# Moving one value projection of a perceiver kernel from step 3 to step 5 of the slot

## The chip, the cores and the metric

The kernel runs on one core of a Trainium2 chip. Its time is the device time of the whole program in microseconds. TensorE (PE), VectorE (DVE), ScalarE (ACT), GpSimd (POOL) and the sync engine (SP, which issues the transfers) each run their own list of instructions in the order in which it is written, and meet through semaphores.

## The reference

There are 16 batches of 64 query tokens, 256 wide, and for each batch 1601 context tokens, 256 wide. The part around the change is a cross-attention with 16 heads of 16 columns and a temperature that the scores themselves set:

```python
Q, K, V = linear(layernorm(x)), linear(ctx), linear(ctx)      # 16 heads of 16
qk = einsum('bhqd,bhkd->bhqk', Q, K); scores = qk / sqrt(16)
feats = [mean(scores), mean(max(scores)), mean(var(softmax(scores)))]
hidden = gelu(gelu(feats @ w1.T + b1) @ w2.T + b2)
t = exp(clip(hidden @ w3.T + b3))
x = x + linear(softmax(qk / (2 t)) @ V)
```

A gated state-space block (layer norm, a convolution of three taps, tanh and sigmoid gates, a scan, two projections) and a feed-forward block with activations and weights rounded to FP4 come after it. The kernel calls these two the tail.

## The kernel before

The work of one batch is spread over **slots** of 32 **steps**. `run` (L248) writes 20 slots, for b = -1 to 19. In slot b, TensorE computes the first scores of batch b (`scores`, L639, two units in each even step, 32 in all: 4 chunks of 400 keys by 8 head pairs), from which ScalarE takes exponentials (`exp1`, L903) and VectorE the maxima (`maxima`, L1173) and the sums (`sums`, L1182). The second pass over batch b-1, with its temperature, is `scores2` (L659), `exp2` (L912) and `values` (L683). It begins in step 14 and ends in step 11 of the next slot, with nothing of `scores2` in steps 4 and 5 (`S2_IDLE`, L76). Keys and values of a batch are projected from seven context blocks of 256 tokens: `PJ_PLAN` (L67) says in which step which block is projected. ("k", 4, 0) is the key projection of block 4 for this slot's batch, ("v", 4, 0) its value projection, and a last number of 1 means the next batch.

Three facts of the order matter. All projections go through one PSUM bank, `pjp`. A projection (12 matmuls, L605 for keys and L612 for values) waits until the one before it in the plan has been copied out of the bank (`pj_free`, L595), and that copy is an ACTIVATE of ScalarE one step later (`project`, L862; L882 for keys, L869 for values). In ScalarE's step the copy stands behind `exp2` and `exp1`.

Within the step, TensorE takes `scores`, `scores2`, `temperature` of an even step and `values` first, then the projection, then `temperature` of an odd step, then the tail. `scores` of unit u needs the exponential of unit u-3 (three PSUM banks, L648). ScalarE does `exp1` of a unit one step after its number, VectorE its maximum in the step of its number.

The temperature of batch b-1 is worked out in the first ten steps of slot b: `statistics` of VectorE in steps 1, 3, 8 and 10 (`STATS_AT`, L79), and three small matmuls of `temperature` (L617) in steps 5, 6 and 7 (`MLP_AT`, L80; L631, L634, L636) with a GELU between them (`gelu`, L886): the first at the end of ScalarE's step 5, the second at the start of its step 6. GELU and exp use different function tables, so that each such stretch has a table load ahead of the first GELU and another ahead of the next exponential.

```python
                need(pe, pj_free, use - 1 if s.b == -1 else use)      # PE, a projection
                if step in plan:
                    project(s, *plan[step])
                if step % 2 == 1 and step in MLP_AT and s.has(1, B):
                    temperature(s, MLP_AT[step])
                    if s_.has(0, B - 1):                               # ScalarE
                        exp1(s_, u)
                    s_, at = s.unit(step, 1)
                    if at in uses:
                        project(s_, *uses[at])
```

Of the kernel before, what the change touches and what calls it, by code (L numbers as in the profile page):

```python
# [58 lines left out]
def unit1(u):  # L59
# [4 lines left out]

PJ_PLAN = [(1, ("k", 4, 0)), (3, ("v", 4, 0)), (7, ("k", 5, 0)), (9, ("v", 5, 0)), (11, ("k", 6, 0)),  # L67
           (12, ("v", 6, 0)), (13, ("m",)), (17, ("k", 0, 1)), (19, ("v", 0, 1)), (21, ("k", 1, 1)), (23, ("v", 1, 1)),
           (25, ("k", 2, 1)), (27, ("v", 2, 1)), (29, ("k", 3, 1)), (31, ("v", 3, 1))]
N_M = sum(w[0] == "m" for _, w in PJ_PLAN)  # L70
N_OLD = sum(w[0] != "m" and w[-1] == 0 for _, w in PJ_PLAN)
N_NEW = len(PJ_PLAN) - N_M - N_OLD

# [60 lines left out]
class Slot:  # L134
# [91 lines left out]
    def plan(self):  # L226

        got = []
        for step, what in PJ_PLAN:
            if what[0] == "m":  # L230
# [1255 lines left out]
```

## Time and profile before

| | us |
|---|---|
| median of 3 runs | 1270.26 (1270.15 to 1270.69) |
| the profiled execution, its own time | 1270.26 |
| its span, first to last instruction | 1268.0 |
| around the span | 2.26 |
| PE busy | 1154.9 (91%) |
| DVE busy | 823.7 (65%) |
| ACT busy | 767.9 (61%) |
| POOL busy | 403.4 (32%) |
| mean granted clock of TensorE | 0.863 |

A busy share counts the time in which an instruction of the engine is under way. Matmuls overlap and their ends are modelled, so 91% doesn't say that TensorE ran at its peak. The granted clock is 1.00 where TensorE has its full 2.4 GHz and 0.50 where it has 1.2 GHz. In rows of a timeline, instructions that follow each other are merged, the first number is the start in us from the span's start and the second how long the group took.

### The profile page before, as it was taken

How to read it: one execution, taken by the hardware profiler on the slowest of the kernel's cores; microseconds unless marked ns; L12 is line 12 of the kernel's file. 1: busy time of each engine (PE TensorE's matmuls, PEld its weight loads, DVE VectorE, ACT ScalarE, POOL GpSimd, SP SyncE). 2: the span in 40 equal slices, each digit the busy share in tenths (PEclk: the TensorE clock that was granted, in tenths of full speed). 3: DMA queues.
4: the chain of work that ended last, by engine and by line, in shares of the span. 5: the costliest groups of instructions: out<-in, count | busy, mean ns of one | idle time of the engine just before them, and what ended most of it. 6: DMA issues, size and time to landing. Idle time of an engine off the chain costs nothing.

```text
span 1268.0 us, 39200 instructions
## 1 busy us (share of the span) xinstructions
PE 1154.9 (91%) x14964; PEld 931.3 (73%) x14964; DVE 823.7 (65%) x2124; ACT 767.9 (61%) x1547; POOL 403.4 (32%) x416
## 2 busy tenths in 40 slices
PE   3778899999999999999999999999999999999935
PEld 2545687878777877788887878788878878776622
DVE  4457666666767776777667766777677776762232
ACT  2434586757667775777667756777577766662310
POOL 2366351313234313432333323431343233201210
PEclk9857698969789998999799979998899979985855
DMA  4600110101010101010111111020101000000000
GB/s 126 193 19 26 30 28 15 56 22 35 16 38 11 52 10 43 20 43 19 35 28 34 28 27 35 5 59 3 47 14 44 18 18 3 6 7 1 2 5 4
DMA packets 46812, 38.85 MB, mean 31 GB/s; under 512 B 14576, under 2 KB 46000, under 8 KB 46640
## 3 DMA queue, kind: packets, MB, share of 16 engines
q1 hardware_dynamic: 46640, 36.41, 10.5%
q8 instruction: 125, 2.05, 0.7%
q14 instruction: 47, 0.39, 0.1%
HBM read 34.30 MB, written 2.10 MB: 29 GB/s over the span
## 4 chain that ended last, share of the span: by engine, by line
PE 69%; DVE 16%; issue 6%; ACT 4%; DMA 2%; POOL 1%; SPq 1%; DVEq 0%; ACTq 0%; POOLq 0%
PE s1p L651 13%; PE s2p L677 12%; PE pjp L612 11%; PE pjp L605 10%; PE pvp L694 8%; DVE est L1185 4%; DVE negm L1179 3%; PE tlp L808 2%; PE tlp L790 2%; PE tlp L784 2%; PE s2p L667 1%; PE tlp L751 1%; PE tlp L771 1%; ACT ering L909 1%; PE tlp L729 1%
## 5 line engine op out<-in xcount | busy, mean ns | idle before, releaser
L1179 DVE TENSOR_REDUCE negm<-s1p 128x1 f32<-128x400 f32 (+1 forms) x512 | 289.3, 565 | 172.3 <-PE s1p L651 167.2
L909 ACT ACTIVATE ering<-s1p,negm 128x400 f32<-128x400 f32 (+1 forms) x512 | 305.5, 597 | 135.0 <-DVE negm L1179 131.5
L918 ACT ACTIVATE pring<-s2p 128x512 f32<-128x512 f32 (+1 forms) x448 | 251.8, 566 | 154.9 <-PE s2p L677 154.7
L651 PE MATMUL s1p<-kt,qbd 32*128 32x400 f32 (+1 forms) x1024 | 303.7, 595 | 11.2 <-ACT ering L909 8.9
L1185 DVE BATCH_NORM_STATS2 est<-ering 128x6 f32<-128x400 f32 (+1 forms) x512 | 290.2, 567 | 29.8 <-ACT ering L909 29.8
L677 PE MATMUL s2p<-q2bd,kt 32*128 32x128 f32 (+1 forms) x3328 | 253.2, 285 | 0.0
L677 PEld LDWEIGHTS s2p<-q2bd,kt 32*128 32x128 f32 (+1 forms) x3328 | 241.8, 196 | 7.5
L605 PE MATMUL pjp<-cr,wkv 128*128 128x256 f32 (+1 forms) x1344 | 215.3, 317 | 24.5 <-DVE vt L1151 18.9
L605 PEld LDWEIGHTS pjp<-cr,wkv 128*128 128x128 f32 x1344 | 192.6, 219 | 41.4 <-issue 27.0
L1083 POOL TENSOR_TENSOR cr<-stage,cr 128x512 fp32r<-128x512 f32 (+1 forms) x112 | 132.1, 1180 | 246.2 <-ACT cr L900 246.1
L612 PE MATMUL pjp<-wkv,cr 128*128 128x256 f32 (+1 forms) x1200 | 188.9, 310 | 13.4 <-ACT kt L882 13.2
L612 PEld LDWEIGHTS pjp<-wkv,cr 128*128 128x128 f32 (+1 forms) x1200 | 163.9, 203 | 31.8 <-ACT kt L882 21.2
L651 PEld LDWEIGHTS s1p<-kt,qbd 32*128 32x128 f32 x1024 | 100.3, 200 | 75.0 <-ACT ering L909 35.1
L694 PE MATMUL pvp<-pring,vt 128*32 128x64 f32 x6656 | 148.7, 231 | 0.2
L1069 POOL TENSOR_TENSOR ksum<-ksum,kt 128x512 f32<-128x512 f32 (+1 forms) x80 | 82.8, 1035 | 203.4 <-ACT kt L882 203.4
L694 PEld LDWEIGHTS pvp<-pring,vt 128*32 128x32 f32 x6656 | 110.0, 115 | 48.8 <-issue 24.8
L667 PE MATMUL s2p<-shrow,ones_r 32*128 32x512 f32 (+1 forms) x448 | 132.8, 501 | 5.5 <-ACT pring L918 4.6
L882 ACT ACTIVATE kt<-pjp 128x512 f32<-128x512 f32 (+1 forms) x112 | 62.2, 556 | 37.1 <-PE pjp L605 35.2
L1178 DVE COPY feat<-s1p 128x2 f32<-128x2 f32 x128 | 19.7, 154 | 91.0 <-PE s1p L651 90.4
L869 ACT ACTIVATE vt<-pjp 128x512 f32<-128x512 f32 (+1 forms) x108 | 61.2, 567 | 25.0 <-PE pjp L612 19.1
L900 ACT ACTIVATE cr<-stage 128x512 fp32r<-128x512 f32 (+1 forms) x112 | 65.3, 583 | 9.7 <-DMA stage<-in_ctx 9.7
L667 PEld LDWEIGHTS s2p<-shrow,ones_r 32*128 32x128 f32 (+1 forms) x448 | 50.4, 184 | 26.1 <-ACT pring L918 16.8
(186 smaller groups left out, 1017.2 us busy)
## 6 DMA issues: line engine op xcount, KB each, us to landing
stage<-in_ctx SPq DMA_DIRECT2D x96, 256.0 KB, 2.9
qbd<-q_dram SPq DMA_DIRECT2D x128, 8.0 KB, 1.6
stage<-in_ctx SPq DMA_DIRECT2D x16, 65.0 KB, 2.7
vt<-in_x SPq DMA_DIRECT2D x1, 1024.0 KB, 6.4
q_dram<-late SPq DMA_DIRECT2D x1, 1024.0 KB, 4.5
late<-in_x SPq DMA_DIRECT2D x8, 128.0 KB, 3.0
out_y<-late SPq DMA_DIRECT2D x8, 128.0 KB, 1.7
late<-in_gate SPq DMA_DIRECT2D x1, 768.0 KB, 4.8
```

The lines of the kernel that those rows point to most:

```text
L605: mm = nc.tensor.matmul(bank[:, 2 * P * g:2 * P * g + n], wkv[:, 0, wp, d, P * g:P * g + P], c[:, cp, d, 0:n], start=(cp + wp + d == 0), s ...
L612: mm = nc.tensor.matmul(bank[0:m, D * j:D * j + D], c[:, cp, d, P * j:P * j + m], wkv[:, 1, wp, d, :], start=(cp + wp + d == 0), stop=((cp ...
L651: nc.tensor.matmul(s1p[u % 3][:, 0:w], qbd[s.par][rows, g, :], kt[s.par][rows, g, lo:lo + w], start=True, stop=True).then_inc(s1_full, 1)
L667: nc.tensor.matmul(s2p[v % 2][0:ms[0], 0:DB * P * n], ones_r[rows, 0:ms[0]], shrow[rows, :, :].unsqueeze(1).to_broadcast([RT, n, DB, P]), ...
L677: mm = nc.tensor.matmul(s2p[v % 2][0:ms[i], at:at + P], kt[1 - s.par][rows, g, lo:lo + ms[i]], q2bd[1 - s.par][rows, g, :], start=False, s ...
L694: mm = nc.tensor.matmul(pvp[32 * q:32 * q + 32, SQ * r:SQ * r + SQ], vhead(1 - s.par, k + i, ms[i], g, r, j), pring[0:ms[i], v % NPR, at:a ...
L909: nc.scalar.activation(ering[:, u % 3, 0:w], s1p[u % 3][:, 0:w], ACT.Exp, bias=negm[s.par][:, p, c:c + 1]).then_inc(s1_exp, 1)
L918: nc.scalar.activation(pring[0:m, v % NPR, 0:n], s2p[v % 2][0:m, 0:n], ACT.Exp).then_inc(s2_exp, 1)
L1069: nc.gpsimd.tensor_tensor(ksum[:, :, 0:m], was, k[:, :, 2 * P * w:2 * P * w + m], ALU.add).then_inc(ks_part, 1)
L1083: nc.gpsimd.tensor_tensor(c[:, 1, :, 0:n], stage[:, w, :, 0:n], c[:, 0, :, 0:n].bitcast(F32), ALU.subtract).then_inc(ctx_lo, 1)
L1179: nc.vector.tensor_reduce(negm[s.par][:, p, ch:ch + 1], s1p[u % 3][:, 0:w], AX.X, ALU.max, negate=True).then_inc(s1_max, 1)
L1185: nc.vector.bn_stats(est[:, p, ch, :], ering[:, u % 3, 0:CH[ch][1]]).then_inc(s1_sum, 1)
```

## The change

One entry of the plan of projections moves two steps later, from step 3 to step 5. Nothing else is edited. The number of projections and their order stay as they are. In slots 0 to 15, TensorE's 12 matmuls for block 4's values stand in step 5, ahead of the first matmul of the temperature, instead of in step 3. ScalarE's copy of their result stands in step 6 instead of step 4, behind `exp1` of that step.

```diff
-PJ_PLAN = [(1, ("k", 4, 0)), (3, ("v", 4, 0)), (7, ("k", 5, 0)), (9, ("v", 5, 0)), (11, ("k", 6, 0)),
+PJ_PLAN = [(1, ("k", 4, 0)), (5, ("v", 4, 0)), (7, ("k", 5, 0)), (9, ("v", 5, 0)), (11, ("k", 6, 0)),
            (12, ("v", 6, 0)), (13, ("m",)), (17, ("k", 0, 1)), (19, ("v", 0, 1)), (21, ("k", 1, 1)), (23, ("v", 1, 1)),
            (25, ("k", 2, 1)), (27, ("v", 2, 1)), (29, ("k", 3, 1)), (31, ("v", 3, 1))]
```

## Rows read from the trace of the kernel before

**Rows 1.** The page's first line, and the granted clock of the core.
```profile
span 1268.0 us, 39200 instructions
...
core 0: 1268.0 us, clock 0.863
```

**Rows 2.** Instructions grouped by line: count | busy, mean ns of one | idle before.
```profile
L909 ACT ACT_TABLE_LOAD x15 | 19.2, 1283 | 0.3
...
L1069 POOL TENSOR_TENSOR ksum<-ksum,kt 128x512 f32<-128x512 f32 (+1 forms) x80 | 82.8, 1035 | 203.4 <-ACT kt L882 203.4
```

**Rows 3.** Timeline of TensorE's matmuls, steps 3 to 10 of one slot.
```profile
529.40 1.68 PE L612 MATMUL pjp<-wkv,cr 128*128 128x256 f32 x12
531.01 0.94 PE L651 MATMUL s1p<-kt,qbd 32*128 32x400 f32 x4
...
532.92 0.49 PE L631 MATMUL tlp<-fm,w1m 128*64 128x16 f32 x6 [0.39 <-DVE fm L1225]
533.34 1.09 PE L651 MATMUL s1p<-kt,qbd 32*128 32x400 f32 x3
...
535.42 0.39 PE L634 MATMUL tlp<-hid,w2s 64*128 64x16 f32 x2 [0.18 <-ACT hid L888]
535.74 1.65 PE L605 MATMUL pjp<-cr,wkv 128*128 128x256 f32 x12
537.32 0.39 PE L636 MATMUL tlp<-hid,w3b 64*128 64x16 f32 x2
538.07 1.57 PE L651 MATMUL s1p<-kt,qbd 32*128 32x400 f32 x3 [0.36 <-ACT ering L909]
...
540.91 2.93 PE L612 MATMUL pjp<-wkv,cr 128*128 128x256 f32 x12
543.77 0.73 PE L651 MATMUL s1p<-kt,qbd 32*128 32x400 f32 x2
```

**Rows 4.** Timeline of ScalarE in the same slot.
```profile
529.57 0.60 ACT L909 ACTIVATE ering<-s1p,negm 128x400 f32<-128x400 f32 x1
530.06 0.59 ACT L918 ACTIVATE pring<-s2p 128x512 f32<-128x512 f32 x1
...
531.11 0.60 ACT L869 ACTIVATE vt<-pjp 128x512 f32<-128x512 f32 x1
...
535.85 0.27 ACT L888 ACTIVATE hid<-tlp,cols 64x16 f32<-64x16 f32 x1 [0.48 <-PE tlp L634]
536.13 1.28 ACT L909 ACT_TABLE_LOAD   x1
537.43 0.59 ACT L909 ACTIVATE ering<-s1p,negm 128x400 f32<-128x400 f32 x1
537.92 0.59 ACT L918 ACTIVATE pring<-s2p 128x512 f32<-128x512 f32 x1
```

**Rows 5.** Timeline of TensorE's matmuls, steps 5 to 10 of the next slot.
```profile
597.99 0.49 PE L631 MATMUL tlp<-fm,w1m 128*64 128x16 f32 x6 [1.07 <-DVE fm L1225]
598.41 1.73 PE L651 MATMUL s1p<-kt,qbd 32*128 32x400 f32 x3
...
602.08 2.93 PE L605 MATMUL pjp<-cr,wkv 128*128 128x256 f32 x12
604.94 0.61 PE L636 MATMUL tlp<-hid,w3b 64*128 64x16 f32 x2
605.47 0.60 PE L651 MATMUL s1p<-kt,qbd 32*128 32x400 f32 x2
...
607.15 1.68 PE L612 MATMUL pjp<-wkv,cr 128*128 128x256 f32 x12
608.77 1.09 PE L651 MATMUL s1p<-kt,qbd 32*128 32x400 f32 x3
```

**Rows 6.** Stretches: us, busy us of each engine, PEclk, DMA share, GB/s.
```profile
520.00:590.00 70.00, 67.96 (x1055) 56.95 (x1050) 53.27 (x142) 51.31 (x106) 26.55 (x27) 0.98 0.11 29
590.00:660.00 70.00, 68.43 (x872) 55.72 (x870) 48.06 (x121) 44.87 (x91) 20.20 (x23) 0.85 0.11 28
```

## The prediction

> **What bounds the kernel now.** I read the page first. One core, a span of 1268.0 us and a mean granted clock of 0.863 [rows 1]. The chain of waits at the end of the page is mostly TensorE, so what matters is where TensorE stands still, and at which clock it runs. The profiled execution took 1270.26 us, which is also the median, so its span plus 2.26 us is the measured time, and every difference below is added to 1270.26.
>
> Then I read the timelines of TensorE and ScalarE over the steps that the edit touches, for two slots that follow each other. They stand for the fifteen slots (b = 1 to 15) that have both a block-4 value projection and a temperature: the exp table is loaded again exactly 15 times [rows 2], once in each. Slot 0 has the projection and no temperature, slot 16 the temperature and no such projection.
>
> In both slots the reader should follow three things. First, the temperature's first matmul (L631) waits for VectorE's statistics, 0.39 us in one slot and 1.07 us in the other [rows 3, 5]. So there is a gap in step 5, and the edit puts work into it. Second, after the temperature's second matmul (L634, over at 535.81) ScalarE does the second GELU (535.85), loads the exp table (1.28 us) and only then does the exponential that ends at 538.02 [rows 4]. TensorE fills that time with the key projection of block 5 (535.74) and the third small matmul, and waits only 0.36 us for that exponential [rows 3]. Third, the projection of step 3 was copied out at 531.11 [rows 4], long before block 5's key projection wanted the bank.
>
> **The part that looks like a gain.** Step 3 loses 12 matmuls, 1.61 us from the projection's start to the next scores (529.40 to 531.01) [rows 3]. What then stands first in TensorE's list is the pair of scores of step 4. The second of the pair needs the exponential that started at 529.57 and ended at 530.17; `values` behind it needs the one that ended at 530.65 [rows 4]. Neither depends on the moved projection, so TensorE now waits there, where the projection hid the wait. The second scores matmul starts near 530.2 and takes 0.5 (half of the 0.94 for the pair); `values` starts near 530.7 and takes 0.6 (531.01 to 532.53, where the gap of 0.39 begins, less the 0.94 of the scores), the projection 1.6. That ends at 532.9, and the small matmul starts then, where it started at 532.92 [rows 3]. The end of VectorE's statistics doesn't move either, since it hangs on maxima and exponentials of step 3. In the other slot the gap of 1.07 us is filled and a like one opens in step 4. So the front of the slot gains nothing: I cost it at 0, with bounds of -0.4 (the gap of rows 3, if the wait in step 4 is shorter than I think) and +0.3.
>
> **The part that costs.** ScalarE's copy of the moved result goes from step 4, where ScalarE was idle after it, to step 6, behind the second GELU, the table load and the exponential of unit 5. Instructions of ScalarE follow each other at 0.49 us here (537.43, 537.92) and take 0.60 [rows 4]. So the copy would start at 537.92 and end at 538.52. Block 5's key projection needs that bank and comes next on TensorE. It starts near 538.57 instead of 535.74, 2.83 us later. Queued behind it are the temperature's third matmul and the scores of step 8, so nothing covers the wait.
>
> Against that, the waits that TensorE had behind the table load disappear, because ScalarE goes on with its exponentials while the projection runs. I add the head of the slot from the scores of step 6 to those of step 10. Before: 10.43 us (533.34 to 543.77) and 10.36 us (598.41 to 608.77) [rows 3, 5]. The pieces without a wait and at the full clock: step 6 with the second small matmul 2.40 (533.34 to 535.74), the key projection 1.58, the small matmul 0.39 [rows 3], step 8 1.68 (605.47 to 607.15), the value projection of step 9 1.62 (607.15 to 608.77) [rows 5]. Together 7.67. With the wait of 2.83 that is 10.50, only 0.07 and 0.14 us more than before. The kernel before uses the same time in another way: it has less waiting, but one of its blocks runs at the half clock (2.93 us for 12 matmuls instead of 1.65 or 1.68: L612 in rows 3, L605 in rows 5).
>
> So the clock decides. Waits of about 1 us in all came before the fall in each slot (0.36 us and the gaps until 540.91 in the one, 1.07 us in the other) [rows 3, 5]. After the change there is one uninterrupted wait of 2.8 us right ahead of the key projection. I take it that the clock falls there in every slot. Prices: the key projection low costs 1.28 (604.94 less 602.08 is 2.86, against 1.58), the small matmul behind it 0.14 (0.53 against 0.39) [rows 3, 5]; together with the 0.07 or 0.14 above, 1.5 us a slot. If the low level lasts over the value projection too, 1.24 more (543.77 less 540.91 is 2.86, against 1.62): 2.8 us. The sum over 15 slots is 22.5 us at the one and 42 us at the other. Rows 5 show a low stretch over seven microseconds long, rows 3 a short one, so I take the middle, 31 us: 1301.
>
> The Trainium skill, in "TensorE: Matmul & The Clock Gate", Part 1, says that for modelling the penalty of the ramp is under 1% of a typical kernel's span. By that rule the terms of the clock would be left out and the heads would come out equal, so that the change would do nothing. The mean clock of 0.863 [rows 1] is 27% of the span at the half level, and the row decides.
>
> Nothing else moves. The edit issues no transfer. The key sums of GpSimd, which wait for the copies of key blocks, come some 2.8 us later, but GpSimd idles 203.4 us in total ahead of 80 of them [rows 2], and their result is needed only from unit 24.
>
> **Rivals.** (a) The low stretch spreads: the scores of step 6 run low too, 3.67 us (598.41 to 602.08) against 2.40 [rows 3, 5]. That is 1.27 more a slot, 4.0 in all, 61 us, 1331. For it: every slot now has the longer wait. Against: the gap of step 5 is filled just ahead. (b) No more low time than before. The wait and the disappearing waits balance, +0.1 us a slot, 1272, no change. For it: the head has 7.67 us of work in either order. Against: a single wait longer than any in the rows. (c) Faster, by the clock alone. Stretches of 70 us alternate between a mean clock of 0.98 and 0.85 [rows 6]. The difference of 0.13 is worth at most 9 us in such a stretch if TensorE bounds all of it, 64 us over seven. With no gap ahead of step 6, the weak stretches could come up to the strong ones. It decides once more than 4.4 us a pair of slots is won back (31 us over seven pairs), half of that bound; at three quarters of it (48 us) the time is 1253. Against: the gap doesn't vanish, it moves to step 4, and a larger one is added.
>
> **How the numbers follow.** One or two low blocks a slot, the forecast: 0.80, with 1301 and its own range 1285 to 1316. (a) 0.08. (b) 0.06, of which a part ends barely slower. (c) 0.06. A measurement of this kernel can tell about 0.2% (2.5 us). The range of 1283 to 1317 leaves out (b) and (c), most of (a) and a little of the forecast's edges. Faster 0.06, same 0.05, slower 0.89.
>
> **What would show it.** In the profile after: a wait of TensorE of some 2.8 us ahead of L605 in step 7, put down to ACT vt L869, 15 times (40 us in all, where before it is not there); L631 without its wait on VectorE, and a new wait of about 0.5 to 1 us on ScalarE in step 4; the L869 copy behind the exponential that follows the table load; L605 at 2.9 us for its 12 matmuls; a mean clock below 0.863. I am wrong if that wait is there and the heads still take 10.4 us (then it is (b), and the clock was not hurt), or if the waits later in the slot shrink by more than I have counted.

## The result, and the profile after

| | us |
|---|---|
| before, median of 4 runs | 1270.20 (1265.66 to 1270.69) |
| after, median of 4 runs | 1311.09 (1310.67 to 1316.09) |
| ratio after to before | 1.0339 (95% interval 1.0305 to 1.0373) |
| profiled execution after, its own time | 1311.66 (span 1309.4) |

The change makes the kernel 41 us slower. The forecast was 1301 with a range of 1283 to 1317. The profiled executions differ by as much: spans of 1268.0 and 1309.4 us. The ratios of this document leave out, for each kernel, the runs over 1.5% above its fastest, so that where the fastest run of the kernel before is near 1250 us, as in the experiments, they lie above the ratio of the medians. This is the page's head after, with the busy line of TensorE, and the core's granted clock ([rows 1] before).

```profile
span 1309.4 us, 39200 instructions
...
PE 1155.3 (88%) x14964; PEld 928.9 (71%) x14964; DVE 822.0 (63%) x2124; ACT 768.2 (59%) x1547; POOL 403.0 (31%) x416
...
core 0: 1309.4 us, clock 0.861
```

TensorE is busy for as long as before (1155.3 against 1154.9 us), so its idle time grew by 41 us, as much as the span. That doesn't say that the clock cost nothing: the busy time is made up differently, as the heads below show. The mean clock is the same to 0.002. The waits of TensorE say where it stood (us in total, times, longest), the first line before, the second after:

```profile
PE pjp L605 <- ACT vt L869: 1.9, 1, 1.9
```

```profile
PE pjp L605 <- ACT vt L869: 45.7, 16, 3.6
```

L605 is the key projection, L869 ScalarE's copy of the value projection. The one of 3.6 us lies outside the fifteen slots; the others take 2.75 or 2.83 us each, in all 15. The timeline of TensorE in one slot, steps 4 to 9, answers to [rows 3]:

```profile
550.42 1.79 PE L651 MATMUL s1p<-kt,qbd 32*128 32x400 f32 x4
...
552.72 1.68 PE L612 MATMUL pjp<-wkv,cr 128*128 128x256 f32 x12
554.33 0.52 PE L631 MATMUL tlp<-fm,w1m 128*64 128x16 f32 x6
554.78 0.70 PE L651 MATMUL s1p<-kt,qbd 32*128 32x400 f32 x2
...
556.47 0.39 PE L634 MATMUL tlp<-hid,w2s 64*128 64x16 f32 x2 [0.19 <-ACT hid L888]
559.69 2.93 PE L605 MATMUL pjp<-cr,wkv 128*128 128x256 f32 x12 [2.83 <-ACT vt L869]
562.54 0.61 PE L636 MATMUL tlp<-hid,w3b 64*128 64x16 f32 x2
563.08 1.03 PE L651 MATMUL s1p<-kt,qbd 32*128 32x400 f32 x2
...
564.71 1.08 PE L694 MATMUL pvp<-pring,vt 128*32 128x64 f32 x32
565.72 2.50 PE L612 MATMUL pjp<-wkv,cr 128*128 128x256 f32 x10
```

The moved projection (552.72) now runs up to the temperature's first matmul (L631), which waits for nothing. Then comes the hole: nothing between 556.86 and 559.69. Behind it the groups run at the half clock: the key projection takes 2.93 as in [rows 5], `values` 1.08 (at the full clock it takes 0.65), and the value projection at 565.72 is slow again (the window of this view ends inside it, and the next scores start at 568.58). ScalarE in the same slot, which answers to [rows 4]:

```profile
556.90 0.27 ACT L888 ACTIVATE hid<-tlp,cols 64x16 f32<-64x16 f32 x1 [0.48 <-PE tlp L634]
557.18 1.28 ACT L909 ACT_TABLE_LOAD   x1
558.48 0.59 ACT L909 ACTIVATE ering<-s1p,negm 128x400 f32<-128x400 f32 x1
558.97 0.59 ACT L869 ACTIVATE vt<-pjp 128x512 f32<-128x512 f32 x1
...
562.65 0.60 ACT L882 ACTIVATE kt<-pjp 128x512 f32<-128x512 f32 x1 [1.15 <-PE pjp L605]
566.25 0.21 ACT L985 ACTIVATE lt<-lt 128x16 f32<-128x16 f32 x1 [3.00 <-DVE lt L1234]
```

GELU, load, exponential, copy, and 0.13 us after the copy's end the key projection starts. The granted clock of this head, in four stretches (length, busy us of each engine, PEclk, DMA share, GB/s):

```profile
556.90:559.60 2.70, 0.00 (x0) 0.00 (x0) 1.66 (x4) 2.67 (x5) 2.54 (x3) 0.89 0.00 0
559.70:563.00 3.30, 3.30 (x14) 3.08 (x14) 0.00 (x0) 2.15 (x5) 0.93 (x1) 0.50 0.02 5
563.10:565.70 2.60, 2.60 (x47) 1.76 (x46) 0.89 (x2) 0.15 (x1) 1.18 (x1) 0.50 0.00 0
565.80:568.50 2.70, 2.70 (x12) 2.56 (x12) 1.36 (x5) 1.96 (x6) 0.47 (x1) 0.50 0.00 0
```

The first is the wait: TensorE did nothing, and the clock fell toward its end. The 9 us behind it all run at 1.2 GHz. In 13 of the 15 slots the clock fell between 0.5 and 2.7 us after the start of the wait. In the second and third slot it was low already, since 5.3 and 8.6 us before the wait.

Taking the head of each of the 15 slots as the prediction did, from the scores of step 6 to those of step 10, gives 10.40 us on average before (9.04 to 11.82) and 13.24 after (11.21 to 14.70). That is 2.84 us a slot, 42.5 us in all. The 14 stretches between the heads come to 806.6 us before and 804.6 after. So the growth of the heads is the whole loss on balance.

The low clock moved as well. At 1.2 GHz the 15 heads spent 82 us before and 139 after, the 14 stretches between them 109 and 87, the whole span 348 and 365. About 22 of the 139 us fall into the waits themselves. And between the heads two things cancel: there is less low time, and the front of each slot got longer. These are the front of the slot shown before (from the moved projection to the scores of step 6) and after (from the scores of step 4, with the projection in step 5, to those of step 6), both at the full clock:

```profile
529.40:533.34 3.94, 3.55 (x60) 2.69 (x54) 3.73 (x14) 2.46 (x6) 0.45 (x1) 1.00 0.00 0
```

```profile
550.42:554.78 4.36, 4.36 (x60) 2.98 (x54) 4.15 (x15) 2.28 (x5) 0.48 (x1) 1.00 0.00 0
```

It took 0.42 us longer here, 0.30 to 0.60 us longer in twelve slots, and 1.4 to 2.9 us longer in the first three, where a part of it ran low.

### The profile page after: what moved, and what is told of

Its sections match the earlier page's. It is cut to its first block, busy times and chain, and to the rows that moved or that the text cites. A ratio compares the mean times of both kernels' runs of the same rounds, so it can differ in the third digit from the quotient of the medians.

```text
span 1309.4 us, 39200 instructions
## 1 busy us (share of the span) xinstructions
PE 1155.3 (88%) x14964; PEld 928.9 (71%) x14964; DVE 822.0 (63%) x2124; ACT 768.2 (59%) x1547; POOL 403.0 (31%) x416
## 3 DMA queue, kind: packets, MB, share of 16 engines
q1 hardware_dynamic: 46640, 36.41, 10.2%
q8 instruction: 125, 2.05, 0.6%
## 4 chain that ended last, share of the span: by engine, by line
PE 65%; DVE 16%; issue 9%; ACT 5%; POOL 2%; DMA 1%; SPq 1%; DVEq 0%; ACTq 0%; POOLq 0%
PE pjp L605 11%; PE pjp L612 11%; PE s2p L677 10%; PE s1p L651 10%; PE pvp L694 7%; DVE est L1185 4%; DVE negm L1179 3%; PE tlp L808 2%; PE tlp L790 2%; PE tlp L784 2%; PE s2p L667 1%; PE tlp L751 1%; PE tlp L771 1%; DVE feat L1202 1%; ACT ering L909 1%
## 5 line engine op out<-in xcount | busy, mean ns | idle before, releaser
L605 PE MATMUL pjp<-cr,wkv 128*128 128x256 f32 (+1 forms) x1344 | 219.4, 321 | 70.6 <-ACT vt L869 45.7
L605 PEld LDWEIGHTS pjp<-cr,wkv 128*128 128x128 f32 x1344 | 196.1, 223 | 87.8 <-issue 58.5
L677 PE MATMUL s2p<-q2bd,kt 32*128 32x128 f32 (+1 forms) x3328 | 249.7, 284 | 0.0
L612 PE MATMUL pjp<-wkv,cr 128*128 128x256 f32 (+1 forms) x1200 | 191.8, 314 | 11.7 <-ACT kt L882 11.4
L612 PEld LDWEIGHTS pjp<-wkv,cr 128*128 128x128 f32 (+1 forms) x1200 | 167.3, 208 | 30.2 <-ACT kt L882 17.7
L667 PE MATMUL s2p<-shrow,ones_r 32*128 32x512 f32 (+1 forms) x448 | 127.3, 503 | 5.9 <-ACT pring L918 4.6
L869 ACT ACTIVATE vt<-pjp 128x512 f32<-128x512 f32 (+1 forms) x108 | 61.0, 565 | 19.0 <-PE pjp L612 14.3
L900 ACT ACTIVATE cr<-stage 128x512 fp32r<-128x512 f32 (+1 forms) x112 | 65.3, 583 | 10.2 <-DMA stage<-in_ctx 10.2
```

The costliest lines, as they stand in the source:

```text
L605: mm = nc.tensor.matmul(bank[:, 2 * P * g:2 * P * g + n], wkv[:, 0, wp, d, P * g:P * g + P], c[:, cp, d, 0:n], start=(cp + wp + d == 0), s ...
L612: mm = nc.tensor.matmul(bank[0:m, D * j:D * j + D], c[:, cp, d, P * j:P * j + m], wkv[:, 1, wp, d, :], start=(cp + wp + d == 0), stop=((cp ...
L667: nc.tensor.matmul(s2p[v % 2][0:ms[0], 0:DB * P * n], ones_r[rows, 0:ms[0]], shrow[rows, :, :].unsqueeze(1).to_broadcast([RT, n, DB, P]), ...
L677: mm = nc.tensor.matmul(s2p[v % 2][0:ms[i], at:at + P], kt[1 - s.par][rows, g, lo:lo + ms[i]], q2bd[1 - s.par][rows, g, :], start=False, s ...
```

## The experiments

Each kernel ran beside the kernel before on one chip, in three sets on three chips. The kernel before itself ranged from 1248.41 to 1272.38 us in them, with medians of 1269.08, 1268.17 and 1268.99. I give both the medians and the ratios.

**The projection in step 4.** One number of the plan.

```diff
-PJ_PLAN = [(1, ("k", 4, 0)), (5, ("v", 4, 0)), ...
+PJ_PLAN = [(1, ("k", 4, 0)), (4, ("v", 4, 0)), ...
```

> The value projection of block 4 goes to step 4 instead of step 5. TensorE's list is then instruction for instruction that of the changed kernel (the projection behind the values of step 4, ahead of the temperature's first matmul), and only ScalarE's copy of the result comes earlier: in step 5, ahead of the first GELU and both table loads. If the copy behind the table load is the whole cost, the 2.83 us wait ahead of the key projection is gone in all 15 slots, the wait on VectorE ahead of L631 stays filled, and the time is 1262 to 1273 us. If the cost is on TensorE's side (the projection ahead of the temperature's first matmul, or the wait that it uncovered in step 4), the time stays at 1300 to 1311 us.

Measured: 1264.23 us (1261.90 to 1266.84) beside 1269.08 of before; ratio 1.0088 (1.0036 to 1.0140), while the ratio of the medians is 0.996. Either way the 41 us are gone. The order of instructions on TensorE, VectorE, GpSimd and SP is the same as in the changed kernel; only ScalarE's differs. TensorE first, then ScalarE, in one slot:

```profile
529.89 1.68 PE L612 MATMUL pjp<-wkv,cr 128*128 128x256 f32 x12
531.50 0.52 PE L631 MATMUL tlp<-fm,w1m 128*64 128x16 f32 x6
...
534.12 0.39 PE L634 MATMUL tlp<-hid,w2s 64*128 64x16 f32 x2 [0.67 <-ACT hid L888]
534.45 1.65 PE L605 MATMUL pjp<-cr,wkv 128*128 128x256 f32 x12
536.03 0.39 PE L636 MATMUL tlp<-hid,w3b 64*128 64x16 f32 x2
536.78 1.57 PE L651 MATMUL s1p<-kt,qbd 32*128 32x400 f32 x3 [0.37 <-ACT ering L909]
```

```profile
531.90 0.59 ACT L869 ACTIVATE vt<-pjp 128x512 f32<-128x512 f32 x1
532.51 1.28 ACT L888 ACT_TABLE_LOAD   x1
```

The copy ends at 532.49, ahead of both loads, and pushes the first GELU back (a wait of 0.67 us instead of 0.18 [rows 3]). The key projection starts on time and at the full clock. So TensorE's new order costs nothing on balance. That rules out the rival that the projection is harmful ahead of the temperature.

**The copy alone.** The projection stays in step 3, its copy goes to step 6.

```diff
-                    if at in uses:
+                    if at in uses and at != 3:
                         project(s_, *uses[at])
+                    if at == 5 and 3 in uses:
+                        project(s_, *uses[3])
```

> The projection stays in step 3 as in the kernel before, and only ScalarE's copy of it moves, from step 4 to step 6 behind the exponential that follows the table load: one half of the change alone. If the copy is the cause: a wait of 2.8 us ahead of L605 in step 7, 15 times, and 1303 to 1318 us, with the wait ahead of L631 (0.4 to 1.1 us) back as well. If TensorE's order is the cause: 1268 to 1272 us.

Measured: 1318.44 us (1314.27 to 1318.92), 0.4 above what I had written; ratio 1.0513 (1.0461 to 1.0565); by the medians 49 us above before. The waits:

```profile
PE pjp L605 <- ACT vt L869: 46.2, 17, 3.6
...
PE tlp L631 <- DVE fm L1227: 8.9, 10, 1.6
```

One half of the change alone brings the whole loss, and the old wait of the temperature (8.9 us) besides. Fifteen of the 17 waits are the ones of step 7, 2.75 or 2.83 us each. The filled gap of the full change was worth at most the few us between this and 1311 to 1314.

**The wait filled with matmuls.** Eleven matmuls, not the nine of the expectation. The trace has two records for each of them (x22).

```diff
+                    if step == 7 and s.has(1, B - 1):
+                        for k in range(11):
+                            nc.tensor.matmul(pvp[:, 2 * P:3 * P], ident[:, :], ident[:, :],
+                                             start=(s.b == 1 and k == 0), stop=True, skip_group_check=True)
                     if step in plan:
                         project(s, *plan[step])
```

> The changed kernel with nine matmuls added that nobody reads (identity times identity, 128 columns, into the unused half of the bank of the values), ahead of the key projection of step 7 in the 15 slots. They run while TensorE would wait for the copy, so that it waits as long in time but isn't idle. If the low clock behind the wait is what costs, as my head sum of 10.5 us at the high clock has it, the key projection takes 1.6 us instead of 2.86 and step 8 1.7 instead of 2.6, and the time falls to 1270 to 1285 us. If the wait itself costs, whatever the clock, it stays at 1305 to 1315 us, and if the added matmuls delay anything, it is above that.

Measured: 1271.39 us (1265.45 to 1278.82) beside 1269.08; ratio 1.0148 (1.0066 to 1.0230), clock 0.905. One slot:

```profile
604.35 0.39 PE L634 MATMUL tlp<-hid,w2s 64*128 64x16 f32 x2 [0.18 <-ACT hid L891]
604.67 2.72 PE L834 MATMUL pvp<-ident 128*128 128x128 f32 x22
607.57 1.64 PE L605 MATMUL pjp<-cr,wkv 128*128 128x256 f32 x12 [0.18 <-ACT vt L872]
609.14 0.39 PE L636 MATMUL tlp<-hid,w3b 64*128 64x16 f32 x2
609.46 0.60 PE L651 MATMUL s1p<-kt,qbd 32*128 32x400 f32 x2
...
610.92 1.68 PE L612 MATMUL pjp<-wkv,cr 128*128 128x256 f32 x12
612.53 0.99 PE L651 MATMUL s1p<-kt,qbd 32*128 32x400 f32 x3
```

From the end of L634 to the key projection it still takes 2.83 us (604.74 to 607.57), all but 0.18 of it useless work, and the head still shrinks to 10.0 us on average. The key projection takes 1.64, step 8 1.46 (609.46 to 610.92), the value projection 1.61.

**The same, with nine and with five, beside the changed kernel.**

```diff
-                        for k in range(11):
+                        for k in range(9):      # and range(5)
```

> The changed kernel itself, on the same chip as the two runs after it. 1308 to 1317 us, 15 waits of 2.75 to 2.83 us ahead of the key projection of step 7.

> The changed kernel with nine added matmuls in the wait (the run before had eleven, although its note said nine). If the low clock is what the wait costs, nearly the same as with eleven: 1262 to 1275 us, and a mean granted clock near 0.90. If the eleven helped in some other way, or hurt where they ran at the low clock, 1250 to 1262 or above 1280 us.

> The same with five added matmuls at the start of the wait, so that about half of it (1.4 us) stays idle. If the clock is lost in proportion to the idle time, half of the 41 us comes back: about 1290 us. If an idle stretch of 1.4 us is as bad as one of 2.8 us (in the run with tanh, 1.40 us was enough to have the key projection at 2.92 us), it stays above 1300 us; if it takes more than 1.4 us for the clock to fall, 1262 to 1275 us as with nine.

| on one chip | median us | range | clock | mean head |
|---|---|---|---|---|
| before | 1268.99 | 1250.23 to 1272.38 | | |
| changed | 1314.49 | 1312.88 to 1318.54 | 0.860 | 13.01 |
| with nine | 1275.69 | 1269.05 to 1283.69 | 0.908 | 9.80 |
| with five | 1290.55 | 1288.14 to 1300.71 | 0.875 | 10.25 |

Clock and head are those of the profiled executions, which took 1313.23, 1269.05 and 1300.71 us: the fastest of its kernel with nine, the slowest with five. The other executions had clocks of 0.852 to 0.861, 0.888 to 0.904 and 0.887 to 0.891.

Ratios to before: 1.0365 (1.0340 to 1.0389), 1.0057 (1.0034 to 1.0079), 1.0157 (1.0140 to 1.0174). Nine useless matmuls a slot take 38.8 us off (1275.69, 0.7 above my range). Five take off 23.9, a bit over half, near the proportional case. But not in the way I had written. In eleven slots the remaining wait was 1.44 or 1.52 us, and in ten of them the key projection stayed at the full clock, as in the slot below. In the other four the added matmuls ran low and left 0.32 or 0.40 us.

```profile
553.82 1.38 PE L834 MATMUL pvp<-ident 128*128 128x128 f32 x10
556.72 1.68 PE L605 MATMUL pjp<-cr,wkv 128*128 128x256 f32 x12 [1.52 <-ACT vt L872]
```

Its heads are short (10.25), and the stretches between them long, 59.9 us on average against 58.0 in the changed kernel's profile on this chip. Two things stand in them: 141 us at 1.2 GHz against 99, and three waits of TensorE of 2.45 to 2.50 us for which the trace names no releaser ("issue") and which the changed kernel doesn't have. This is the first:

```profile
538.62 0.79 PE L651 MATMUL s1p<-kt,qbd 32*128 32x400 f32 x2 [2.45 <-issue]
```

Where these waits come from stays open. So the 23.9 us are not the clean price of half a wait.

**GELU replaced by tanh, before and after.** Tanh shares the table with exp, so the loads vanish (one is left of the 32 of the kernel before); the temperature comes out different.

```diff
-                nc.scalar.activation(hid[:, n, :], tlp[0:DH, 0:H], ACT.Gelu,
+                nc.scalar.activation(hid[:, n, :], tlp[0:DH, 0:H], ACT.Tanh,
```

> The kernel before with tanh in place of GELU in the two small activations of the temperature (so its temperature is another one). Tanh stands in the exp table, so that both table loads of each slot go. It is the base for the next run. No wait ahead of the key projection of step 7; the heads of the slots lose the 0.36 us wait behind the load: 1245 to 1270 us.

> The changed kernel with the same tanh. If the copy waits behind GELU, load and exponential in turn, the wait ahead of the key projection shrinks by the 1.28 us of the load, from 2.83 to about 1.5 us, and the time is 5 to 25 us above that of the kernel before with tanh (less waiting and a clock that falls for less long). If the cost of the change had nothing to do with what stands ahead of the copy on ScalarE, the distance stays at 41 us.

Measured: 1268.08 us (1256.81 to 1278.60) and 1293.76 (1284.44 to 1295.60), beside 1268.17 of before; ratios 0.9981 (0.9952 to 1.0010) and 1.0182 (1.0144 to 1.0221). Between the two the change costs 25.7 us instead of 41. One slot after, with tanh:

```profile
475.79 0.39 PE L634 MATMUL tlp<-hid,w2s 64*128 64x16 f32 x2
477.58 2.92 PE L605 MATMUL pjp<-cr,wkv 128*128 128x256 f32 x12 [1.40 <-ACT vt L869]
```

The wait falls from 2.83 to 1.40 us. The load of 1.28 is nearly all of that difference. So the copy waits behind exactly what stands ahead of it on ScalarE. Here 1.40 us of idling was followed by a projection at the half clock, which in the slot with five added matmuls it wasn't after 1.52. In all 15 slots with tanh the key projection took longer than its 1.58 at the full clock (1.9 to 2.9). The upper end of my 25 was passed by 0.7 us. The loads themselves are worth nothing to the kernel before: without them its median doesn't move. Its heads do get shorter, 8.67 us instead of 10.40, but the stretches between them grow from 57.6 to 59.0 us, with 131 us at 1.2 GHz instead of 109.

The Trainium skill, in "ScalarE: Activation LUTs", section "What ACT_TABLE_LOAD costs", puts a switch of table sets at some 1283 ns of load and 1380 ns of drain, 2.66 us. The load agrees (1.28). A drain ahead of it or behind isn't seen here: GELU ends at 557.17, the load runs 557.18 to 558.46, the exponential starts at 558.48.

**Step 4 again, and with its other waits filled.** The second adds seven matmuls to each slot where TensorE still waits: one in step 3, two ahead of the temperature's second matmul, one behind its third, and three ahead of the tail's state projection.

```diff
+            def spare(n, first=False):
+                for k in range(n):
+                    nc.tensor.matmul(pvp[:, 2 * P:3 * P], ident[:, :], ident[:, :], start=(first and k == 0),
+                                     stop=True, skip_group_check=True)
...
+                    if s.has(1, B - 1) and step == 3:
+                        spare(1, s.b == 1)
...
+                            if s.has(1, B - 1):
+                                spare(2)
                             temperature(s, MLP_AT[step])
...
+                        if step == 7 and s.has(1, B - 1):
+                            spare(1)
...
                 elif pos == T_AT["state"]:
+                    if now.has(3, B - 1):
+                        spare(3)
```

> The projection in step 4 once more, with more rounds, since the kernel before ranged from 1248 to 1271 us in the last call. If filling the gap ahead of the temperature is worth anything, the ratio to the kernel before is 0.990 to 0.998; if the gap only moves, 0.998 to 1.002.

> The projection in step 4, and matmuls that nobody reads in the waits that are left: one in step 3, two ahead of the temperature's second matmul, one behind its third, three ahead of the state projection of the tail. If idle time of TensorE costs mostly by the clock, the mean granted clock rises above the 0.891 of the version without them and the time falls by 3 to 20 us. If the low stretches have another cause, the clock stays and the time rises by up to 10 us, for matmuls that don't fit into a wait.

Measured beside 1268.17 of before: step 4 again 1261.51 us (1258.53 to 1268.36), ratio 0.9990 (0.9944 to 1.0036); with the fillers 1270.57 (1257.10 to 1275.43), ratio 1.0005 (0.9974 to 1.0035), clock 0.887 against 0.894. By its median step 4 is 0.4% and 0.5% faster than before in the two sets; by the ratio of the second it is the same. I can't call it a gain. The fillers brought no time. The two clocks are those of the slowest execution with them and of the fastest without; over all executions the clock is 0.892 on average with them and 0.889 without, so it stayed. That speaks against the first theory of the expectation but doesn't settle it. With the fillers the heads took 9.45 us instead of 10.00, the stretches between them 58.9 instead of 57.5, and in these stand three waits of 2.05 to 2.74 us without a releaser, which the kernel without fillers doesn't have.

## Why the prediction held, and where it missed

1. **The front gains nothing.** It doesn't gain, but it isn't 0 either. The projection fills the gap ahead of L631, and a wait opens in step 4: 0.38 to 0.98 us in eight slots (0.50 in every other slot from the sixth on) and 2.86 in the first, and in the slot shown it hides inside the scores (1.79 us for their row instead of 0.94). I had put the front at 0 with an upper bound of +0.3; it lost 0.30 to 0.60 us in twelve slots. In the slot shown the mis-sized term is the second scores matmul, which I took as half of a pair (0.5 us): alone it held TensorE for 0.87 us (551.27 to 552.14), as long as the pair did before (531.01 to 531.88). The sum of the 14 stretches hid this, since 22 us of low time left them (by the key projection's price, 1.28 of 2.86 us, an estimate of 10 us).
2. **The copy behind the table load.** Forecast: start 2.76 us after L634's end, a wait of 2.8 us, 15 times, put down to ACT vt L869. Measured: 2.83 or 2.75 us in each of the 15. (The copy of [rows 4] starts at 531.11 and ends at 531.71, which changes nothing.) The copy-alone run gives the loss without TensorE's part of the change, and step 4 gives TensorE's part without the loss.
3. **Nothing covers it.** The third small matmul and the scores of step 8 stood behind it, as the timeline shows.
4. **The waits that disappear.** I had worked out that a head without low time would be 10.50 us, no longer than before. With the wait filled by eleven it was 10.0, by nine 9.80, all of it at the full clock. So the statement holds, with the pieces sized 0.5 to 0.7 us too long (step 8 takes 1.46 at the full clock, not 1.68), and it is why filling the wait takes nearly all of the loss away.
5. **The clock falls behind the wait.** L605 ran low in all 15 slots (2.9 us in each). In 13 of them the clock fell during the wait; in two it had fallen before the wait began, so that there the wait isn't what brought it down.
6. **The size of it: the miss.** I had 1.5 us a slot if only the key projection ran low and 2.8 if the value projection did too, and took the middle, 31 us (the middle of 22.5 and 42 is 32.3). The heads grew by 2.84 us, 42.5 in all. The term that failed is how long the low level lasts: over the key projection, step 8 and the value projection in the slot shown (9 us of PEclk 0.50), and over most of the value projection (2.6 to 2.9 us) in 11 of the 15. Step 8 at the low clock took 2.64 us (563.08 to 565.72) where I had reckoned 1.68 in either case. The upper sum, a head of 13.16 us, comes near the mean of 13.24, but by luck as well: step 8 took 2.33 on average instead of 1.68, the value projection 2.47 instead of 2.86, since it ran at the full clock in four slots, and step 6 with the second small matmul 2.25 instead of 2.40. [Rows 5] had shown a low stretch of over seven microseconds behind a gap of only 1.07 us, which spoke for the upper sum.
7. **The mean clock.** I said that it would lie below 0.863. It was 0.861, and 0.854 to 0.860 in the other four executions: below, but barely. The low time of the heads grew by 57 us, that of the stretches between them fell by 22, and over the whole span, with its start and end, it grew by 17 us.

The rivals: (a), with step 6 low as well, came in two of the fifteen slots (heads of 14.70 us), where the clock had fallen before step 6; in the others the filled gap stands right ahead of it and step 6 ran at the full clock (554.78 to 556.47 in the slot shown). (b) needed the clock to hold, which takes useless matmuls. (c) had its mechanism (no gap ahead of step 6) in the step-4 kernel, where it is worth 5 to 7 us by the medians, if anything.

Nine matmuls a slot that keep TensorE busy give back 38.8 of 1314.5 us, 3.0%. The Trainium skill's rule in "TensorE: Matmul & The Clock Gate", Part 1, that the ramp costs under 1% of a typical span, doesn't hold for this kernel, which falls to the half level again and again (mean clock 0.861).

What is not separated: the filled kernels also run at a higher clock than the kernel before (0.908 against 0.863), so the 38.8 us contain low time that the kernel before had too. How much of the 41 us is the wait and how much the clock can only be estimated, for the head: the kernel before spent 5.5 of its 10.40 us low, so at the full clock it would take about 7.95 (by the key projection's price, 1.28 of 2.86). With the wait filled by nine it takes 9.80. That puts some 1.9 of the 2.84 us to the wait itself and some 1.0 to the clock, about 28 and 15 us.

## What to carry to other kernels

Moving a matmul also moves the copy that frees its bank, and the copy's place in the other engine's list can matter more than the matmul's: look at what stands ahead of it there (here a GELU, a table load and an exponential), and at who wants the bank next. One step's difference (4 instead of 5) decides between 1264 and 1311 us. When a wait as long as this one (2.83 us) opens on TensorE, price all the work behind it at the low clock, for as long as the low stretches behind waits last in the trace (here mostly 7 to 10 us), and not the next block alone. When a sum over stretches comes out as forecast, look at its terms: here a longer front and less low time hid each other.

## What the runs showed of the hardware

- Behind a wait of 2.75 or 2.83 us the clock was low in all 15 slots. In the 13 in which it fell during the wait it stayed low for 3.4 to 10.2 us, once for 20. Filling the wait with matmuls that nobody reads saved 38.8 us of 1314.5. Filling waits of 0.4 to 1.0 us saved nothing (1270.57 against 1261.51), in a kernel in which three new waits of 2.05 to 2.74 us came up.
- Short waits don't act alike: with tanh, the key projection ran low for all or a part of its time behind each of the 15 waits of 1.32 or 1.40 us; with five added matmuls it stayed at the full clock behind ten of eleven waits of 1.44 or 1.52 us.
- Two scores matmuls that start together held TensorE for 0.87 us (531.01 to 531.88), and one that started alone for 0.87 us too (551.27 to 552.14).
- The kernel before varied by 1.9% from run to run (1248.41 to 1272.38 us) with the same instructions; the fastest of one set had the higher mean clock (0.889 at 1248.41, 0.861 at 1271.24).
